# An attention and mixture-of-experts layer on one core: expert weights cut into seven blocks of 128 columns in five banks, and the second batch combined in groups of four tiles

## The chip, the cores and the metric

The kernel runs on one core of a Trainium2 chip. The metric is the device time of one execution in microseconds (us). Before the change it is 647.96 us, the median of three runs (647.68 to 648.48).

## The reference

Two layers on x of shape (2, 2048, 128): linear attention with the delta rule, then eight experts with two chosen for each token. Each is followed by a layer norm of input plus output.

```python
x = _layernorm(x + _L0_attn_ref(x, ...))
# _moe_forward, E = 8 experts, K = 2, capacity = int(2048 * 2 / 8 * 1.25) = 640
h1 = jnp.einsum('ebcm,emh->ebch', dispatch, w1)      # w1, w3: (8, 128, 448)
h3 = jnp.einsum('ebcm,emh->ebch', dispatch, w3)
expert_out = jnp.einsum('ebch,ehm->ebcm', jax.nn.silu(h1) * h3, w2)   # w2: (8, 448, 128)
final = jnp.einsum('ebcm,bsec->bsm', expert_out, combine_mask)
x = _layernorm(x + final)
```

## The kernel before, in words

The program is written out by hand, engine by engine, and ordered by semaphores; no scheduler moves anything. It has three stages.

1. **Attention**, up to about 352 us. It ends with each token scattered into the slots of its experts in HBM (`slots_in`), and the normed rows stored in HBM (`x1_store`). The change does not touch its order.
2. **Experts**: 16 units n, one for each of 8 experts in each of 2 batches (n from 8 on is the second batch). A unit has 640 tokens, taken as two halves of 320 (`HALF`). PE does three things for it, in this order:
   - `hidden(n)`: w1 and w3 times the tokens. The operands are split into a high and a low part, so that each product is three matmuls (high by high, high by low, low by high). Before, F = 448 is cut into four chunks of 112 (`FC, FW = 4, F // 4`). For each chunk and half, a group s of 8, PE runs 3 matmuls for w1 and 3 for w3. Group s uses the PSUM banks 2 + g and 4 + g with g = s % 2, so it must wait until the product of group s - 2 is out of them.
   - `flip(n + 1)`: the tokens of the next unit turned by 5 transposes.
   - `down(n)`: w2 times the gated product, 5 tiles of 128 tokens by 4 chunks; each of the 20 matmuls is float32 and shows as two records.
   
   ScalarE (`gates_of`, `turn`, `y_out`) takes Silu of w1's product (8 times a unit, into `hs`), makes the high part of the next unit's weights after groups 2 and 5 (`w_high`), makes the high part of the turned tokens, and copies the unit's result out. VectorE (`unit`) works out five small row numbers (`rows`), multiplies `hs` by w3's product into `hb` (`gated`, 8 times), makes the low parts (`w_low`, `x_low`). GpSimd (`send_back`) writes the unit's rows to `results` in HBM by 5 indirect transfers.
3. **Combining**: an output tile is x1 plus its two expert rows, each times its gate, then normed. `combine` does a pair of tiles at a time: loads by SP (`load_c`), four multiply-adds, `bn_stats`, `bn_aggr` and the variance on VectorE; GpSimd takes the root with a power (`c_rstd`); VectorE norms the pair (`normed`); SP stores it. The first batch's 8 pairs are put between the units of the second batch. The second batch's 8 pairs come when all units are done.

SP issues all of the transfers of stage 2 and 3 in program order: `load_unit(n + 2)` waits for `down(n)` to finish before it loads w2, and stands in the same queue as `load_c` and `store_c`.

Of the kernel before, what the change touches and what calls it, by code (L numbers as in the profile page):

```python
# [7 lines left out]
F32 = mybir.dt.float32  # L8
# [8 lines left out]
P = 128  # L17
# [4 lines left out]
FC, FW = 4, F // 4  # L22
# [10 lines left out]
EPS = 1e-5  # L33
SCALE = DK ** -0.5
# [80 lines left out]
def build(nc, x, xT, WkT, WqT, Wvb, Wg, Wo, norm_w, gateT, w1, w2, w3, out):  # L115
# [14 lines left out]
    with ctx:  # L130
        def sb(name, shape, dt=F32):
            return ctx.enter_context(nc.sbuf_tensor(name, shape, dt))

        def sem(name):
            return ctx.enter_context(nc.semaphore(name))
# [113 lines left out]
        w2s = sb("w2s", [FW, 2, FC, D])  # L249
# [3 lines left out]
        hs = sb("hs", [FW, 2, HALF])  # L253
        hb = sb("hb", [FW, 2, FC, CAP])
# [12 lines left out]
        yb = xk[:, 1, 12:14]  # L267
        rstd_c = sb("rstd_c", [P, 2])
# [114 lines left out]

        block = ctx.enter_context(nc.Block())
# [6 lines left out]
        def _(sp):  # L391
# [77 lines left out]
            def load_weights(n, e, par):  # L469
                wait(sp, wl_ready, 2 * (n - 1))  # L470
                for k, w in enumerate((w1, w3)):
                    sp.dma_start(w13[:, par, k, :], w[bass.ds(e, 1)].rearrange("o p f -> p (o f)")).then_inc(ew_ld[par], 16)
                wait(sp, y_mm, n - 1)
                sp.dma_start(w2s[:, par], w2[bass.ds(e, 1)].rearrange("o (c p) d -> p (o c) d", p=FW)).then_inc(w2_ld[par], 16)
# [55 lines left out]

            sp.wait_ge(y_back[0], 16 * CT * E)
            sp.wait_ge(y_back[1], 16 * CT * E)
            load_c(1, 0, 0)
            load_c(1, 1, 1)
            store_c(E - 1, 1)
            with sp.Fori(0, E // 2 - 1) as i:
                for par in range(2):
                    load_c(1, 2 * i + par + 2, par)
                    store_c(E + 2 * i + par, par)
            for par in range(2):  # L540
                store_c(NC - 2 + par, par)
            for par in range(2):
                sp.wait_ge(out_st[par], 16 * NC // 2)

        @block.tensor
        def _(pe):
# [274 lines left out]
            def flip(n, par):  # L821

                pe.wait_ge(xe_ld[par], 8 * n + 16 - 8 * par)
                wait(pe, xl_ready, 2 * n)
                for i in range(CT):
                    last = nc.tensor.transpose(ps[:, i // 4, P * (i % 4):P * (i % 4) + P], xe[:, par, i, 0:D], ident[:])
                last.then_inc(xeT_mm, 1)

            def hidden(n, par):
                pe.wait_ge(wl_ready, 2 * n + 2)  # L830
                pe.wait_ge(xl_ready, 2 * n + 2)
                for c in range(FC):
                    for g in range(2):
                        s = 2 * c + g
                        wait(pe, h_ready, 8 * n + s - 1)
                        cols = slice(HALF * g, HALF * g + HALF)
                        for k in range(2):
                            for t, (wp, xp) in enumerate(((w13h, xeTh), (w13h, xeTl), (w13l, xeTh))):
                                last = mm(ps[0:FW, 2 + 2 * k + g, 0:HALF], wp[:, par, k, FW * c:FW * c + FW],  # L839
                                          xp[:, par, cols], start=(t == 0), stop=(t == 2))  # L840
                        last.then_inc(h_mm, 1)

            def down(n, par):
                pe.wait_ge(h_ready, 8 * n + 8)
                pe.wait_ge(w2_ld[par], 8 * n + 16 - 8 * par)
                wait(pe, ye_ready, n)
                for i in range(CT):
                    for c in range(FC):
                        last = mm(ps[:, 6 + i // 4, P * (i % 4):P * (i % 4) + P], hb[:, par, c, P * i:P * i + P],  # L849
                                  w2s[:, par, c, :], start=(c == 0), stop=(c == FC - 1))  # L850
                last.then_inc(y_mm, 1)
# [18 lines left out]
            down(B * E - 1, 1)  # L870

        @block.scalar
        def _(act):
# [151 lines left out]
            def turn(n, par):  # L1025
                act.wait_ge(xeT_mm, n + 1)
                wait(act, h_mm, 8 * (n - 1))
                af(xeTh[:, par, 0:512], ps[:, 0, :], ACT.Copy).then_inc(xeT_ready, 1)
                af(xeTh[:, par, 512:CAP], ps[:, 1, 0:CAP - 512], ACT.Copy).then_inc(xeT_ready, 1)
# [12 lines left out]
            def w_high(n, par, k):  # L1042

                act.wait_ge(ew_ld[par], 2 * (8 * n + 16 - 8 * par))
                wait(act, h_mm, 8 * (n - 1))
                af(w13h[:, par, k, :], w13[:, par, k, :], ACT.Copy).then_inc(wh_ready, 1)
# [26 lines left out]

        @block.vector
        def _(dve):
# [8 lines left out]
            v.memset(minus_half[:], -0.5)  # L1084
            v.memset(avg[:], 1.0 / P)
# [223 lines left out]
            def gated(n, par, s):  # L1309
                dve.wait_ge(hs_ready, 8 * n + s + 1)  # L1310
                if s == 0:
                    wait(dve, y_mm, n - 1)
                c, g = s // 2, s % 2
                v.tensor_tensor(hb[:, par, c, HALF * g:HALF * g + HALF], ps[0:FW, 4 + g, 0:HALF], hs[:, g, :],  # L1314
                                ALU.mult).then_inc(h_ready, 1)
# [19 lines left out]
            def x_low(n, par):  # L1335

                for k, cols in enumerate((slice(0, 512), slice(512, CAP))):
                    dve.wait_ge(xeT_ready, 2 * n + k + 1)
                    v.tensor_tensor(xeTl[:, par, cols], ps[:, k, 0:cols.stop - cols.start],
                                    xeTh[:, par, cols].bitcast(F32), ALU.subtract).then_inc(xl_ready, 1)  # L1340
# [62 lines left out]
            combine(1, 0, 0)  # L1403
            normed(E, 0)
            combine(1, 1, 1)
            with dve.Fori(1, E // 2) as i:
                link.enter(i - 1, 8)
                for par in range(2):
                    normed(E + 2 * i + par - 1, 1 - par)
                    combine(1, 2 * i + par, par)  # L1410
            link.leave(E // 2 - 1)
            normed(NC - 1, 1)

        @block.gpsimd
        def _(pool):
# [90 lines left out]
            with pool.Fori(0, E // 2) as i:  # L1506
                for par in range(2):
                    c_rstd(E + 2 * i + par)
# [25 lines left out]
```

## Time and profile before

| | us |
|---|---|
| median of three runs | 647.96 |
| the profiled execution | 646.35 |
| its span, first to last instruction | 644.6 |
| PE busy | 521.4 (81%) |
| VectorE busy | 368.4 (57%) |
| ScalarE busy | 307.8 (48%) |
| GpSimd busy | 321.4 (50%) |

The span is 1.75 us shorter than the time of its own execution, and that execution is 1.61 us below the median. A busy share is an average over stages: PE has no work at all in the last 49 us.

### The profile page before, as it was taken

The numbers are of one execution on the slowest core, as the hardware profiler recorded it, in microseconds if no ns is written. First come the engines' busy times: TensorE is split into PE (matmuls) and PEld (weight loads), VectorE is DVE, ScalarE is ACT, GpSimd is POOL, SyncE is SP. The second block draws the span as 40 slices with busy tenths as digits, with TensorE's granted clock in tenths as the row PEclk, the third lists the DMA queues.
The fourth block names the chain that finished last, engine by engine and source line by source line (L and its number), as shares of the span: only waits on it lengthen the run. The fifth ranks groups of instructions, "written<-read, shape, count | busy, mean of one in ns | idle before, by whom it ended". The sixth has DMA issues, their size and how long they took to land.

```text
span 644.6 us, 19208 instructions
## 1 busy us (share of the span) xinstructions
PE 521.4 (81%) x6948; PEld 401.0 (62%) x6948; DVE 368.4 (57%) x1399; ACT 307.8 (48%) x820; POOL 321.4 (50%) x705
## 2 busy tenths in 40 slices
PE   6417999999999999999882599899999998998000
PEld 4205666666666666666651488888888887887000
DVE  4012477787767777777775244444446666664273
ACT  2214667677776776776653244433434444333000
POOL 2046657777777777778734023333334444333311
PEclk9967999999999999999977599999999999999655
DMA  7932223454432232333113322222235444330351
GB/s 216 397 47 32 32 29 54 116 122 96 102 80 39 52 57 50 55 56 57 39 32 108 98 77 93 85 84 84 87 115 155 145 136 120 116 97 29 89 148 52
DMA packets 137934, 59.25 MB, mean 92 GB/s; under 512 B 90752, under 2 KB 130176, under 8 KB 137856
## 3 DMA queue, kind: packets, MB, share of 16 engines
q1 hardware_dynamic: 131808, 43.45, 28.2%
q0 software_dynamic: 4608, 9.48, 4.5%
q10 hardware_dynamic: 1440, 5.28, 2.0%
q8 instruction: 48, 0.79, 0.5%
q14 instruction: 30, 0.25, 0.1%
HBM read 30.78 MB, written 27.40 MB: 90 GB/s over the span
## 4 chain that ended last, share of the span: by engine, by line
PE 68%; issue 8%; DVE 6%; ACT 5%; POOL 5%; DMA 3%; SPq 2%; ACTq 1%; POOLq 0%; DVEq 0%
PE ps L839 13%; PE ps L849 12%; DVE hb L1314 5%; PE ps L585 5%; PE ps L607 4%; ACT hs L1034 4%; PE ps L599 4%; PE ps L614 4%; PE ps L639 2%; PE ps L767 2%; PE ps L629 2%; PE ps L741 2%; PE ps L649 1%; PE ps L758 1%; PE ps L592 1%
## 5 line engine op out<-in xcount | busy, mean ns | idle before, releaser
L1488 POOL DMA_INDIRECT results<-xk,row x80 | 81.3, 1017 | 161.5 <-ACT xk L1040 126.2
L1314 DVE TENSOR_TENSOR hb<-ps,hs 112x320 f32<-112x320 f32 x128 | 62.8, 491 | 95.8 <-ACT hs L1034 93.5
L1446 POOL TENSOR_TENSOR prod<-a,xs 64x15 f32<-64x15 f32 (+7 forms) x240 | 64.0, 267 | 70.4 <-DVE xs L1190 52.9
L839 PE MATMUL ps<-xeTh,w13h 128*112 128x320 f32 x256 | 88.5, 346 | 9.5 <-DVE hb L1314 7.0
L1034 ACT ACTIVATE hs<-ps 112x320 f32<-112x320 f32 x128 | 56.1, 438 | 62.8 <-PE ps L839 54.3
L849 PE MATMUL ps<-w2s,hb 112*128 112x128 f32 x640 | 75.5, 277 | 9.8 <-DVE hb L1314 9.8
L849 PEld LDWEIGHTS ps<-w2s,hb 112*128 112x128 f32 x640 | 72.7, 192 | 13.4 <-DVE hb L1314 8.0
L1460 POOL DMA_INDIRECT slots_in<-x,slot x64 | 64.2, 1002 | 33.4 <-DVE gates L1272 16.6
L839 PE MATMUL ps<-xeTl,w13h 128*112 128x320 f32 x256 | 80.0, 312 | 0.0
L839 PE MATMUL ps<-xeTh,w13l 128*112 128x320 f32 x256 | 79.8, 312 | 0.0
L1447 POOL TENSOR_TENSOR xs<-xs,prod 64x15 f32<-64x15 f32 (+7 forms) x240 | 65.5, 273 | 18.8
L839 PEld LDWEIGHTS ps<-xeTh,w13h 128*112 128x112 f32 x256 | 45.3, 177 | 27.2 <-DVE hb L1314 22.0
L599 PE MATMUL ps<-y,xTs 128*128 128x512 f32 x64 | 35.9, 649 | 14.8 <-ACT y L885 14.8
L839 PEld LDWEIGHTS ps<-xeTl,w13h 128*112 128x112 f32 x256 | 45.6, 178 | 0.0
L839 PEld LDWEIGHTS ps<-xeTh,w13l 128*112 128x112 f32 x256 | 45.4, 177 | 0.0
L1039 ACT ACTIVATE xk<-ps 128x512 f32<-128x512 f32 x16 | 9.6, 598 | 74.4 <-PE ps L849 74.4
L607 PE MATMUL ps<-xTs,Nq 128*128 128x256 f32 x128 | 36.1, 408 | 8.3 <-ACT V L893 8.3
L585 PE MATMUL ps<-xTs,Mk 128*128 128x256 f32 x128 | 35.8, 406 | 3.5 <-ACT A L898 2.8
L614 PE MATMUL ps<-gq,xTs 128*128 128x512 f32 x64 | 33.8, 611 | 0.0
L607 PEld LDWEIGHTS ps<-xTs,Nq 128*128 128x128 f32 x128 | 24.1, 198 | 14.8 <-issue 11.9
L940 ACT ACTIVATE TT<-x32T 32x256 f32<-32x256 f32 x64 | 26.5, 414 | 13.1 <-DVE x L1136 12.4
L898 ACT ACTIVATE A<-ps 128x512 f32<-128x512 f32 x32 | 18.9, 597 | 21.8 <-PE ps L599 18.9
(187 smaller groups left out, 1029.4 us busy)
## 6 DMA issues: line engine op xcount, KB each, us to landing
w<-w SPq DMA_DIRECT2D x32, 224.0 KB, 3.7
slots_in<-zeros ACTq DMA_DIRECT2D x10, 516.0 KB, 8.5
xe<-slots_in SPq DMA_DIRECT2D x16, 322.5 KB, 3.3
results<-zeros SPq DMA_DIRECT2D x8, 512.0 KB, 4.1
xk<-results SPq DMA_DIRECT2D x32, 128.0 KB, 2.5
w2s<-w SPq DMA_DIRECT2D x16, 224.0 KB, 2.9
xTs<-xT SPq DMA_DIRECT2D x4, 512.0 KB, 6.0
xk<-x SPq DMA_DIRECT2D x4, 512.0 KB, 14.8
```

The costliest lines, as they stand in the source:

```text
L585: last = mm(ps[:, to, 256 * k:256 * k + 256].rearrange("p (b t) -> p b t", b=B), Mk[:, 2 * g + k, :], xTs[:, :, cols(n)], start=True, stop ...
L599: mm(ps[:, to, :], xTs[:, b, cols(n)], y[:, n % 3, b].rearrange("p h t -> p (h t)"), start=True, stop=True).then_inc(fill_mm, 1)
L607: last = mm(ps[:, to, 256 * k:256 * k + 256].rearrange("p (b t) -> p b t", b=B), Nq[:, 2 * g + k, :], xTs[:, :, cols(n)], start=True, stop ...
L614: mm(ps[:, to, :], xTs[:, b, cols(n)], gq[:, n % 2, b].rearrange("p h t -> p (h t)"), start=True, stop=True).then_inc(fill_mm, 1)
L839: last = mm(ps[0:FW, 2 + 2 * k + g, 0:HALF], wp[:, par, k, FW * c:FW * c + FW], xp[:, par, cols], start=(t == 0), stop=(t == 2))
L849: last = mm(ps[:, 6 + i // 4, P * (i % 4):P * (i % 4) + P], hb[:, par, c, P * i:P * i + P], w2s[:, par, c, :], start=(c == 0), stop=(c == ...
L1034: af(hs[:, s % 2, :], ps[0:FW, 2 + s % 2, 0:HALF], ACT.Silu).then_inc(hs_ready, 1)
L1314: v.tensor_tensor(hb[:, par, c, HALF * g:HALF * g + HALF], ps[0:FW, 4 + g, 0:HALF], hs[:, g, :], ALU.mult).then_inc(h_ready, 1)
L1446: link(g.tensor_tensor(pr_, bc(a16[:, j + 1:, j], 2, j + 1), bc(xs[:, 0, j, 0:j + 1], 1, m), ALU.mult))
L1447: link(g.tensor_tensor(xs[:, 0, j + 1:, 0:j + 1], xs[:, 0, j + 1:, 0:j + 1], pr_, ALU.subtract))
L1460: g.indirect_dma_start(out=xs_d[:, :], out_offset=bass.IndirectOffsetOnAxis(ap=to, axis=0), in_=x1[:, p % 2, j, k, :], in_offset=None).the ...
L1488: g.indirect_dma_start(out=y_d[b][:, :], in_=ye[:, par, i, :], in_offset=None, out_offset=bass.IndirectOffsetOnAxis(ap=row[:, par, i:i + 1 ...
```

## The change

It has two parts.

**Experts.** w1 and w3 lie side by side in one array `w13_in`: w1's 448 columns, then w3's last 64, then w3's first 384. That is 896 columns, or seven blocks of 128. Block 3 holds the last 64 columns of both w1 and w3. `hidden` now goes by token half: for each half, first block 3 alone, then the three pairs (w1 block, w3 block), 14 fills of 3 matmuls in all. The fills go round five banks, and each waits for the reader of the fill five before: ScalarE's Silu for a w1 block, VectorE's multiply for a w3 block or block 3. In block 3's group ScalarE reads partitions 0 to 63 and writes 64 to 127. `hb` and `w2s` are padded with zeros to four chunks of 128 (two memsets at the start). `down` starts once the first half is multiplied, and waits for the second before its third tile. The turned tokens' last 128 columns lie in bank 7, beside `down`'s last tile, hence one more wait before that tile; they are turned first on ScalarE and VectorE. w1 and w3 come in one transfer, w2 in two.

**Combining of the second batch.** x1's 2048 rows come to SBUF in one 1 MB transfer while the experts run. When all units are done, SP issues 8 loads of 4 tiles. VectorE takes four tiles at a time. ScalarE takes the root, as exp(-0.5 ln), and norms with a scale and a bias for each partition, one group behind. Four stores of 4 tiles follow. The first batch keeps the old way.

```diff
-FC, FW = 4, F // 4
+FC, FT = F // P, F % P
+HID = 2 * FC + 1
+HB = (1, 2, 3, 4, 5)
+XB, YB, REST = 0, 6, 7
+def chunks_of(s):
+    i, g = s % 4 - 1, s // 4
+    return (i, FC + 1 + i, g) if i >= 0 else (FC, None, g)
...
             def load_weights(n, e, par):
                 wait(sp, wl_ready, 2 * (n - 1))
-                for k, w in enumerate((w1, w3)):
-                    sp.dma_start(w13[:, par, k, :], w[bass.ds(e, 1)].rearrange("o p f -> p (o f)")).then_inc(ew_ld[par], 16)
+                sp.dma_start(w13[:, par].rearrange("p k f -> p (k f)"),
+                             w13_in[bass.ds(e, 1)].rearrange("o p f -> p (o f)")).then_inc(ew_ld[par], 16)
...
             load_slots(0, 0)
             load_slots(1, 1)
+            sp.dma_start(rows_l, x1_d[S:2 * S, :].rearrange("(t p) d -> p t d", p=P)).then_inc(rows_ld, 16)
...
             store_c(E - 2, 0)
+            store_c(E - 1, 1)
 
             sp.wait_ge(y_back[0], 16 * CT * E)
             sp.wait_ge(y_back[1], 16 * CT * E)
-            load_c(1, 0, 0)
-            load_c(1, 1, 1)
-            store_c(E - 1, 1)
-            with sp.Fori(0, E // 2 - 1) as i:
-                for par in range(2):
-                    load_c(1, 2 * i + par + 2, par)
-                    store_c(E + 2 * i + par, par)
+            for g in range(NP // LG):
+                for k in range(TOPK):
+                    sp.dma_start(res_l[:, k, tiles_of(g), :], y_d[1][k * S:(k + 1) * S, :]
+                                 .rearrange("(t p) d -> p t d", p=P)[:, tiles_of(g), :]).then_inc(res_ld[g], 16)
...
             def hidden(n, par):
                 pe.wait_ge(wl_ready, 2 * n + 2)
                 pe.wait_ge(xl_ready, 2 * n + 2)
-                for c in range(FC):
-                    for g in range(2):
-                        s = 2 * c + g
-                        wait(pe, h_ready, 8 * n + s - 1)
...
+                for s in range(8):
+                    c1, c3, g = chunks_of(s)
+                    cols = slice(HALF * g, HALF * g + HALF)
+                    for k, c in enumerate((c1, c3)):
+                        if c is None:
+                            continue
+                        fill = fill_of(s) + k
+                        old, m = (fill - 5, n) if fill >= 5 else (10 + fill if fill < 4 else 9, n - 1)
+                        group, first = filled_by(old)
+                        if first:
+                            wait(pe, hs_ready, 8 * m + group + 1)
+                        else:
+                            wait(pe, h_ready, 8 * m + group + 1)
+                        for t, (w_, x_) in enumerate(((wh, xeTh), (wh, xeTl), (wl, xeTh))):
+                            last = mm(ps[:, HB[fill % 5], 0:HALF], w_[:, P * c:P * c + P], x_[:, par, cols],
+                                      start=(t == 0), stop=(t == 2))
...
             def gate(n, s):
                 act.wait_ge(h_mm, 8 * n + s + 1)
-                wait(act, h_ready, 8 * n + s - 1)
-                af(hs[:, s % 2, :], ps[0:FW, 2 + s % 2, 0:HALF], ACT.Silu).then_inc(hs_ready, 1)
+                wait(act, h_ready, 8 * n + s - 3)
+                src, to = (slice(0, P), slice(0, P)) if s % 4 else (slice(0, FT), slice(FT, P))
+                af(hs[to, s % 4, :], ps[src, HB[fill_of(s) % 5], 0:HALF], ACT.Silu).then_inc(hs_ready, 1)
...
+            def normal(g):
+                act.wait_ge(scale_ready, g + 1)
+                for t in range(LG):
+                    rows = rows_l[:, LG * g + t, :]
+                    last = af(rows, rows, ACT.Identity, scale=rstd_l[:, g % 2, t:t + 1], bias=off_l[:, g % 2, t:t + 1])
+                last.then_inc(last_ready, 1)
+
+            nc.scalar.preload_act_table_set("natural_log_exp_and_others")
+            for g in range(NP // LG):
+                act.wait_ge(var_ready, g + 1)
+                wait(act, scale_ready, g - 1)
+                link(af(ln_l[:, g % 2], ve_l[:, g % 2], ACT.Ln))
+                af(rstd_l[:, g % 2], ln_l[:, g % 2], ACT.Exp, scale=-0.5).then_inc(rstd_ready, 1)
+                if g:
+                    normal(g - 1)
+            normal(NP // LG - 1)
```

How the rows of PE stand where a unit begins, in the last unit; L839 is the matmul of `hidden`, and `h_ready` counts VectorE's multiplies. Before:

```order
L839 MATMUL ps<-xeTh,w13h 112x320 [waits h_ready,xl_ready,wl_ready]
L839 MATMUL ps<-xeTl,w13h 112x320
L839 MATMUL ps<-xeTh,w13l 112x320
L839 MATMUL ps<-xeTh,w13h 112x320
...
L839 MATMUL ps<-xeTh,w13h 112x320 [waits h_ready]
```

Now, at the same place, with L908 as the matmul of `hidden` and `hs_ready` counting ScalarE's Silu:

```order
L908 MATMUL ps<-xeTh,w13h 128x320 [waits hs_ready,xl_ready,wl_ready]
L908 MATMUL ps<-xeTl,w13h 128x320
L908 MATMUL ps<-xeTh,w13l 128x320
L908 MATMUL ps<-xeTh,w13h 128x320 [waits h_ready]
...
L908 MATMUL ps<-xeTh,w13h 128x320 [waits hs_ready]
```

A wait stood ahead of every sixth matmul; now one stands ahead of every third, each on an older fill.

PE's rows between one unit's `hidden` and the next, at the last but one unit; L826 turns tokens, L849 is `down`. Before:

```order
L826 MATMUL ps<-ident,xe 128x128 [waits xl_ready,xe_ld1]
L826 MATMUL ps<-ident,xe 128x128 x4
L849 MATMUL ps<-w2s,hb 128x128 [waits ye_ready,w2_ld0,h_ready]
L849 MATMUL ps<-w2s,hb 128x128 x19
L839 MATMUL ps<-xeTh,w13h 112x320 [waits h_ready,xl_ready,wl_ready]
```

Now, with L884 for the turning and L922 for `down`:

```order
L884 MATMUL ps<-ident,xe 128x128 [waits ye_ready,xl_ready,xe_ld1]
L884 MATMUL ps<-ident,xe 128x128 x4
L922 MATMUL ps<-w2s,hb 128x128 [waits ye_ready,w2_ld0,h_ready]
L922 MATMUL ps<-w2s,hb 128x128 x7
L922 MATMUL ps<-w2s,hb 128x128 [waits h_ready]
L922 MATMUL ps<-w2s,hb 128x128 x7
L922 MATMUL ps<-w2s,hb 128x128 [waits xl_ready]
L922 MATMUL ps<-w2s,hb 128x128 x3
```

The wait for all 8 multiplies moved eight matmuls into `down`; its first wait is for the first four only.

SP's rows after the last unit's loads. Before (L489 and L492 load a pair's x1 and results, L497 stores a pair):

```order
L497 DMA result<-xk 128x2x128 [waits yo_ready] x2
L489 DMA xk<-x_store 128x2x128 [waits cve_ready,y_back1,y_back0]
L492 DMA xk<-results 128x2x128 x2
L489 DMA xk<-x_store 128x2x128 [waits cve_ready]
L492 DMA xk<-results 128x2x128 x2
L497 DMA result<-xk 128x2x128 [waits yo_ready]
```

Now (L591 loads four tiles of one of the two results, L595 stores four tiles, L550 stores a pair of the first batch):

```order
L550 DMA result<-xk 128x2x128 [waits yo_ready] x3
L591 DMA xTs<-results 128x4x128 [waits y_back1,y_back0]
L591 DMA xTs<-results 128x4x128 x7
L595 DMA result<-y 128x4x128 [waits last_ready] x4
```

The first batch's last store moved ahead of the loads, and the loads no longer wait on VectorE.

## Rows read from the trace of the kernel before

**Rows 1.** Busy time of each engine in one unit of the first batch

```profile
451.10:465.60 14.50, 13.26 (x95) 11.91 (x94) 6.58 (x17) 5.94 (x14) 5.19 (x5) 1.00 0.30 93
```

**Rows 2.** Who waited for whom, 377 to 480 us: total us, times, longest

```profile
PEld ps L839 <- DVE hb L1314: 10.1, 26, 0.6
```

**Rows 3.** Timeline of PE at the start of a unit: start, duration, what

```profile
480.26 0.31 PE L839 MATMUL ps<-xeTl,w13h 128*112 128x320 f32 x1
...
481.73 0.31 PE L839 MATMUL ps<-xeTh,w13l 128*112 128x320 f32 x1
...
482.29 0.41 PE L839 MATMUL ps<-xeTh,w13h 128*112 128x320 f32 x1 [0.25 <-DVE hb L1314]
...
482.54 0.31 PE L839 MATMUL ps<-xeTl,w13h 128*112 128x320 f32 x1
```

**Rows 4.** Timeline from the end of that unit's hidden into the next

```profile
488.50 0.31 PE L839 MATMUL ps<-xeTh,w13l 128*112 128x320 f32 x1
...
488.64 0.71 PE L826 MATMUL ps<-ident,xe 128*128 128x128 f32 x5
...
489.31 0.49 DVE L1314 TENSOR_TENSOR hb<-ps,hs 112x320 f32<-112x320 f32 x1 [0.50 <-ACT hs L1034]
...
490.04 4.70 PE L849 MATMUL ps<-w2s,hb 112*128 112x128 f32 x40 [0.69 <-DVE hb L1314]
...
494.50 0.39 PE L839 MATMUL ps<-xeTh,w13h 128*112 128x320 f32 x1
...
496.23 0.49 DVE L1314 TENSOR_TENSOR hb<-ps,hs 112x320 f32<-112x320 f32 x1
```

**Rows 5.** Timeline of PE in the first unit, at the lower clock

```profile
363.26 0.58 PE L839 MATMUL ps<-xeTh,w13h 128*112 128x320 f32 x1 [1.70 <-DVE xeTl L1339]
...
367.64 0.47 PE L839 MATMUL ps<-xeTl,w13h 128*112 128x320 f32 x1
...
367.90 0.35 PE L839 MATMUL ps<-xeTh,w13l 128*112 128x320 f32 x1
```

**Rows 6.** Timeline of SP's queue and VectorE, first pairs combined

```profile
489.81 0.38 SPq L489 DMA_DIRECT2D xk<-x_store  x1
...
493.10 0.81 SPq L472 DMA_DIRECT2D w<-w  x2
493.23 0.61 DVE L1357 SCALAR_TENSOR_TENSOR xk<-xk,gates 128x128 f32<-128x128 f32 x2 [2.33 <-DMA xk<-results]
```

**Rows 7.** Timeline of PE, the last unit's down

```profile
590.41 4.73 PE L849 MATMUL ps<-w2s,hb 112*128 112x128 f32 x40 [1.05 <-DVE hb L1314]
```

**Rows 8.** Timeline of the second batch's combining

```profile
603.02 0.73 POOL L1494 TENSOR_TENSOR rstd_c<-ve,minus_half 128x2 f32<-128x2 f32 x1
603.79 0.60 DVE L1372 TENSOR_SCALAR xk<-xk,mv,rstd_c 128x128 f32<-128x128 f32 x2 [10.67 <-POOL rstd_c L1494]
604.33 0.38 SPq L489 DMA_DIRECT2D xk<-x_store  x1
...
607.76 0.61 DVE L1357 SCALAR_TENSOR_TENSOR xk<-xk,gates 128x128 f32<-128x128 f32 x2 [3.37 <-DMA xk<-results]
...
609.06 0.49 DVE L1301 BATCH_NORM_STATS2 bst<-xk 128x6 f32<-128x128 f32 x2
609.65 0.25 DVE L1305 BATCH_NORM_AGGREGATE mv<-bst 128x2 f32<-128x6 f32 x2
...
637.46 0.60 DVE L1372 TENSOR_SCALAR xk<-xk,mv,rstd_c 128x128 f32<-128x128 f32 x2 [0.81 <-POOL rstd_c L1494]
```

**Rows 9.** Groups by line: count, busy us, mean ns of one, idle before

```profile
L1357 DVE SCALAR_TENSOR_TENSOR xk<-xk,gates 128x128 f32<-128x128 f32 x32 | 9.7, 345 | 5.7 <-DMA xk<-results 5.7
...
L987 ACT ACTIVATE e<-v,nm,rstd 128x8 f32<-128x8 f32 x32 | 12.2, 383 | 0.7 <-DVE nm L1243 0.7
L1029 ACT ACTIVATE xeTh<-ps 128x128 fp32r<-128x128 f32 x16 | 4.3, 271 | 0.0
L980 ACT ACTIVATE vl<-ve 128x2 f32<-128x2 f32 x16 | 3.3, 204 | 3.3 <-DVE ve L1228 2.9
```

More of the change, by code:

```diff
@@ L824, in flip @@
                 wait(pe, xl_ready, 2 * n)
+                wait(pe, ye_ready, n - 1)
                 for i in range(CT):
[L826 removed]
+                    at, cols = flipped(i // 4)
+                    last = nc.tensor.transpose(ps[:, at, cols.start + P * (i % 4):cols.start + P * (i % 4) + P],
+                                               xe[:, par, i, 0:D], ident[:])
                 last.then_inc(xeT_mm, 1)
@@ L846, in down @@
+            def down(n, par, ahead=True):
+                pe.wait_ge(h_ready, 8 * n + 4)
+                pe.wait_ge(w2_ld[par], 2 * (8 * n + 16 - 8 * par))
                 wait(pe, ye_ready, n)
                 for i in range(CT):
-                    for c in range(FC):
-                        last = mm(ps[:, 6 + i // 4, P * (i % 4):P * (i % 4) + P], hb[:, par, c, P * i:P * i + P],
-                                  w2s[:, par, c, :], start=(c == 0), stop=(c == FC - 1))
+                    if i == HALF // P:
+                        pe.wait_ge(h_ready, 8 * n + 8)
+                    if i == 4 and ahead:
+                        pe.wait_ge(xl_ready, 2 * n + 3)
+                    for c in range(FC + 1):
+                        last = mm(ps[:, YB + i // 4, P * (i % 4):P * (i % 4) + P], hb[:, par, c, P * i:P * i + P],
+                                  w2s[:, par, c, :], start=(c == 0), stop=(c == FC))
@@ L1402, in _, with offset @@
             normed(E - 1, 1)
[L1403 to L1412, printed above, removed]
+            def offset(g):
+                dve.wait_ge(rstd_ready, g + 1)
+                wait(dve, last_ready, g - 1)
+                v.scalar_tensor_tensor(out=off_l[:, g % 2], in0=mv_l[:, g % 2, :, 0], scalar=-1.0, in1=rstd_l[:, g % 2],
+                                       op0=ALU.mult, op1=ALU.mult).then_inc(scale_ready, 1)
+            dve.wait_ge(rows_ld, 16)
+            for g in range(NP // LG):
+                dve.wait_ge(res_ld[g], 16 * TOPK)
+                for k in range(TOPK):
+                    for t in range(LG * g, LG * g + LG):
+                        last = v.scalar_tensor_tensor(out=rows_l[:, t, :], in0=res_l[:, k, t, :],
+                                                      scalar=gates[:, 4 * t + 2 + k:4 * t + 3 + k], in1=rows_l[:, t, :],
+                                                      op0=ALU.mult, op1=ALU.add)
+                    link(last)
+                for t in range(LG):
+                    last = v.bn_stats(bst_l[:, t, :], rows_l[:, LG * g + t, :])
+                link(last)
+                apart(dve)
+                for t in range(LG):
+                    last = v.bn_aggr(mv_l[:, g % 2, t, :], bst_l[:, t, :])
+                link(last)
+                v.tensor_scalar(ve_l[:, g % 2], mv_l[:, g % 2, :, 1], EPS, None, ALU.add).then_inc(var_ready, 1)
+                if g:
+                    offset(g - 1)
+            offset(NP // LG - 1)
         @block.gpsimd
```

94 lines of the change are left out of this document (62 added, 32 removed).

## The prediction

> **What bounds the kernel now.** I read the busy time by stretches first, to see which engine each stage hangs on, then the waits, then the timeline of one unit from matmul to matmul. In a unit of the first batch PE is busy for 13.26 of 14.50 us and has the clock at 1.00 throughout, while VectorE has 6.58, ScalarE 5.94 and GpSimd 5.19 [rows 1]. PE's records overlap, though, so being busy hides small stalls. The waits show them: PE's weight loads stood still 26 times, 10.1 us in all, for VectorE's multiply to free a bank, in the seven units from 377 to 480 us [rows 2]. The timeline gives the pace without stalls: ten matmuls from 480.26 to 481.73, so 0.147 us each, start to start; after a wait the next one follows only 0.25 behind, so a wait costs a further 0.10 [rows 3]. Five transposes take 0.71, or 0.55 without the last record's tail, and `down` takes 4.46, from 490.04 to 494.50 [rows 4]. A unit without stalls would be 48 x 0.147 + 0.55 + 4.46 = 12.07.
>
> The 16 units run from 363.26 [rows 5] to 590.41 + 4.46 = 594.87 [rows 7], 231.6 us or 14.5 each. So about 2.4 us a unit is stall: roughly 0.8 before `down`, which starts at 490.04 though the transposes end at 489.35 [rows 4], and the rest inside `hidden`. After the last unit PE is idle and a serial chain of 49.7 us ends the span.
>
> **Fewer matmuls.** `hidden` goes from 48 to 42 matmuls of the same 320 columns: 42 x 0.147 = 6.17 in place of 7.06. `down` keeps 20 matmuls; 128 rows in place of 112 are taken at nothing, since the moving columns stay. The weights of `hidden` have 128 columns, not 112. No row has this kind of matmul with 128. Bounds: no cost, if the 320 moving columns set the pace; 0.147 x 128 / 112 = 0.168, if the weights set it. At the lower clock the same matmul has a pace of 0.26 [rows 5], near twice 0.147, as columns streamed would have it, so I take no cost.
>
> **Five banks.** From the start of a group's last matmul (488.50) VectorE's multiply is over at 489.80, 1.3 later, and ScalarE is done at about 489.3, 0.8 later [rows 4]. A w3 fill now has four fills and its own last matmul before its bank is asked for again, 13 x 0.147 = 1.9; a w1 fill has 10 x 0.147 = 1.5 after its pair's end. Both are longer than needed by over 0.5, and VectorE's and ScalarE's other work in between (making weight parts) is about as long, so waits become short or none. At the unit's start ScalarE must first copy out the last unit's result: the first multiply starts 1.73 after the unit (494.50 to 496.23) and ends at 2.22 [rows 4], and fill five is due at 15 x 0.147 + 0.10 = 2.3. I put 0.25 a unit for such touches.
>
> **The hand-over.** `down` needs only the first half's multiplies, done long before, so its wait goes. Its third tile is due 0.15 + 0.55 + 2/5 x 4.46 = 2.5 after `hidden`'s last matmul starts, against 1.3 for the last multiply; the turned tokens' parts are due at 4.3. A unit is 6.17 + 0.55 + 4.46 + 0.25 = 11.43. What hides ScalarE and VectorE is PE's 11.43 against 5.94 and 6.58 [rows 1]. In the second batch VectorE adds a pair's 0.60 and 2.3 [rows 8], 9.5 in all. There the root is ready 8.9 after a `down` ends (603.75 against 594.87) [rows 7, 8]; then 0.6 + 2.3 + 0.8 for the pair and the row numbers puts the next unit's first multiply at 12.6 - 11.43 = 1.2, before the 1.73 at which it is wanted. That slack is only 0.5.
>
> **What is late next.** Between batches the first pair hangs on the last indirect transfers of the first batch, which hang on GpSimd's pace and not on PE's. Unit 8 starts at 480.03; those transfers are in at 489.81, VectorE starts on the pair at 493.23 [rows 6] and reaches the next unit's first multiply at 496.23 [rows 4], 16.2 after the start. Unit 9 now starts at 11.43, so the multiply is 4.8 into it instead of 1.73: one stall of 3.0. The next weights, issued at 493.10 [rows 6], come late too, but no later than that.
>
> Unit 0 has the lower clock until 367.9 [rows 5]: 17 matmuls at 0.265 and 25 at 0.147, with the rest 4.5 + 3.7 + 0.25 + 0.55 + 4.46 = 13.5. Units 1 to 14 are 14 x 11.43 = 160.0, unit 15, without transposes, 10.9. With 3.0 the sum is 187.4, so the units give 231.6 - 187.4 = 44.2.
>
> The other edits there cost nothing on the path: the two memsets lie in VectorE's idle start, x1's 1 MB goes behind both of the first token loads in SP's queue, and the weights that it delays are wanted a unit later. One more issue a unit for w2 is covered by SP's idle time.
>
> **The combining.** Told on the old clock. The first batch's last pair is normed until 604.39, and SP now stores it (0.4) before the loads, which start at 604.85 in place of 604.33 [rows 8]. The old first pair's 384 KB took 3.43 until VectorE started; the new first group has 512 KB: between 3.43 and 3.43 x 512 / 384 = 4.6, and I take 4.0, so 608.85. Per group VectorE has eight multiply-adds; one lasts 0.345 and two 0.61 [rows 8, 9], so each further one 0.265, four 1.14, two rounds with their waits 2.34. Four statistics are at most twice 0.49, four aggregations at most twice 0.25 [rows 8], with gaps, the variance and the offsets 4.2. Later loads have 4.2 for 512 KB each, more than the 4.0 the first gets with its latency, so they hide. The last group's variance is there at 608.85 + 3 x 4.2 + 4.1 = 625.55. Then two roots' steps at 0.204 [rows 9], 0.5 with waits, and two groups of four norms on ScalarE, since the third group's come first. No row has such a norm: without operands from memory it is 0.27; a small instruction with both is 0.383 against 0.204 [rows 9], so at most 0.45. I take 0.36, 2.9 for eight, with 0.27 and 0.45 as the ends (2.2 and 3.6). The last group is ready at 628.95, against 637.46 + 0.60 = 638.06 now [rows 8]: 9.1. A last store of 256 KB in place of 128 takes back 0.5. The combining gives 8.6.
>
> By the Trainium skill's page "ScalarE: Activation LUTs", section "What ACT_TABLE_LOAD costs", an activation has 186 ns and 0.833 ns an element, each operand by pointer adds 93 ns, and neighbours overlap by 93 ns. By that a norm is an estimated 0.386, eight are 3.1, and the combining would give 8.4. The trace's 383 ns agrees with the page's 379.
>
> **Sum.** 44.2 + 8.6 = 52.8. The profiled execution is 646.35, so 593.5; it lies 1.6 under the median, which gives 595.2 for the median of runs. I say 595.
>
> **The rivals.**
> - *The weights set the pace* (0.168): 42 x 0.021 x 16 = 14 more, 609. For it: 0.147 is above half of 0.265. Against it: that is only a tenth. 7%.
> - *VectorE gets behind*: the slack of 0.5 in the second batch goes, or the weight parts fall on the freed banks. 0.4 to 0.8 a unit is 6 to 12, 601 to 607. 13%.
> - *The waits only move*: ScalarE's and VectorE's chain in `hidden` paces PE as before. Then 2.2 x 16 = 35 stay, 630. Against it: both are idle half the unit [rows 1]. 4%.
> - *The clock falls* (slower than before). If PE's small waits, now possible at each of 14 fills, and the 3.0 stall let its clock fall to 1.2 GHz, a unit is about 42 x 0.265 + 2 x 5.0 = 21, 10 more. It decides from 5.3 units' worth at that clock, since 52.8 / 10 = 5.3; with all units it would be some 750. Against it: the clock is 1.00 now with 2.4 of stall a unit [rows 1]. 3%. This is what the Trainium skill's "TensorE: Matmul & The Clock Gate", section "A second HAM failure mode: psum-queue depth-cycling", warns of: cycling through banks, PE pauses often enough that the clock swings. The trace speaks against it here, with four banks in turn and 1.00.
>
> **How the numbers follow.** The forecast has 70%; a better one (no stall between batches, 0.1 less a unit, 590 or under) 3%. Its own range is 589 to 601: down by the 3.0, 0.1 x 16 and the combining's ends of 1.3, up by 0.3 a unit. Taking in most of VectorE's case gives 588 to 606; what is outside has 18%. A measurement of this kernel can tell 0.2% from no change. Faster by more than that 96%, within it 1%, slower 3%.
>
> **What would show it.** Units in the profile after: 11.4 between two starts, a matmul pace of 0.147, `down` right behind the transposes, few waits of PE's loads. Unit 9 about 3 longer. VectorE's groups 4.2 apart at the end, 8 loads issued in one run. The prediction is wrong if the pace is near 0.168, if PE's loads wait for VectorE for over 0.5 a unit, or if the clock leaves 1.00 between units.

## The result: 588.6 us, below the range

Median 588.62 us (583.84 to 597.58, 10 runs) against 647.77 for the kernel before beside it. The ratio is 0.9067, interval 0.9029 to 0.9106; times 647.77 that is 587.3, 0.7 under the range's lower end of 588 and 7.7 under the forecast of 595. The profiled execution took 584.93, with a span of 583.2. Some executions are slow ones, some per cent longer whatever the kernel: the ratios leave them out (one of the ten here, 597.58), and of the profiles below only that of "before, GpSimd loop written out" is of one.

Busy times of the profile after: PE 492.2 us (84%), VectorE 364.2, ScalarE 316.2, GpSimd 316.2. One unit of the first batch, as in [rows 3, 4], in the timeline of PE: start, duration, what.

```profile
407.15 0.39 PE L908 MATMUL ps<-xeTh,w13h 128*128 128x320 f32 x1
...
413.32 0.31 PE L908 MATMUL ps<-xeTh,w13l 128*128 128x320 f32 x1
413.46 0.71 PE L884 MATMUL ps<-ident,xe 128*128 128x128 f32 x5
414.01 4.63 PE L922 MATMUL ps<-w2s,hb 128*128 128x128 f32 x40
418.39 0.39 PE L908 MATMUL ps<-xeTh,w13h 128*128 128x320 f32 x1
```

Nothing waits. The chain of work that ended last has only PE here, unit after unit: 42 matmuls, 5 transposes, 40 records of `down`.

```profile
385.05 6.15 PE ps L908 x42
391.20 0.55 PE ps L884 x5
391.75 4.47 PE ps L922 x40
396.22 6.16 PE ps L908 x42
```

6.15 over 42 is 0.146 a matmul: 128 weight columns cost what 112 did. A unit is 11.17 in the first batch (11.25 in two of them), and 11.18 to 11.52 in the second, where VectorE also combines pairs. Unit 9, the second after the turn of the batches, is the exception. In the same timeline, with VectorE, ScalarE and SP's queue (compare [rows 6]):

```profile
458.78 4.63 PE L922 MATMUL ps<-w2s,hb 128*128 128x128 f32 x40
...
465.01 0.47 SPq L521 DMA_DIRECT2D w<-w_in  x1
...
465.59 0.62 DVE L1455 SCALAR_TENSOR_TENSOR xk<-xk,gates 128x128 f32<-128x128 f32 x2 [5.12 <-DMA xk<-results]
...
469.28 0.41 PE L908 MATMUL ps<-xeTh,w13h 128*128 128x320 f32 x1 [3.67 <-DVE hb L1411]
...
469.59 0.58 ACT L1121 ACTIVATE w13h<-w 128x448 fp32r<-128x448 f32 x1 [3.43 <-DMA w<-w_in]
...
475.43 4.63 PE L922 MATMUL ps<-w2s,hb 128*128 128x128 f32 x40
```

From `down` to `down` it is 16.65. PE stands 3.67 us behind the first pair's work on VectorE, and ScalarE 3.43 for weights that SP issued behind that pair's loads. Then the clock is low: TensorE's granted clock has two levels here, 0.50 (1.2 GHz) and 1.00 (2.4 GHz), and values between them are a mean over the stretch. The stretches' columns are length, then each engine's busy time, the granted clock before the last two:

```profile
470.00:472.00 2.00, 2.00 (x10) 2.00 (x10) 1.45 (x4) 1.04 (x3) 1.67 (x3) 0.55 1.04 307
472.00:474.00 2.00, 2.00 (x11) 2.00 (x9) 0.89 (x3) 0.90 (x2) 0.44 (x1) 0.60 0.69 265
```

The combining, which answers to [rows 7, 8]:

```profile
542.86 4.63 PE L922 MATMUL ps<-w2s,hb 128*128 128x128 f32 x40
...
556.12 0.60 DVE L1470 TENSOR_SCALAR xk<-xk,mv,rstd_c 128x128 f32<-128x128 f32 x2 [7.77 <-POOL rstd_c L1609]
557.23 6.65 SPq L591 DMA_DIRECT2D xTs<-results  x8
561.33 2.31 DVE L1513 SCALAR_TENSOR_TENSOR y<-xTs,gates,y 128x128 f32<-128x128 f32 x8 [4.61 <-DMA xTs<-results]
...
565.15 2.31 DVE L1513 SCALAR_TENSOR_TENSOR y<-xTs,gates,y 128x128 f32<-128x128 f32 x8
...
576.65 0.17 DVE L1524 TENSOR_SCALAR ve_l<-mv_l 128x4 f32<-128x4 f32 x1
...
577.20 3.17 ACT L1153 ACTIVATE y<-y,off_l,rstd_l 128x128 f32<-128x128 f32 x8
```

Groups are 3.9 apart, and the last norm ends at 580.37. The span ends 2.83 later. Before, it ended 6.54 after the last norm (638.06 to 644.6) [rows 8]. SP's waits at the very end, total us, times, longest, in the kernel before:

```profile
SPq L130 <- PEq L130: 4.4, 1, 4.4
```

and in the kernel after:

```profile
SPq L160 <- PEq L160: 0.2, 1, 0.2
```

**Where the 8.6 us between the forecast of 593.5 for the profiled execution and its 584.93 lie.**

| term | forecast | measured | gives |
|---|---|---|---|
| start of unit 0 | 363.26 | 360.90 | 2.4 |
| 16 units | 187.4 | 186.4 | 1.0 |
| last down to VectorE's first multiply-add | 14.0 | 14.0 | 0 |
| four groups | 16.7 | 15.5 | 1.2 |
| roots and eight norms | 3.4 | 3.55 | -0.15 |
| last norm to the end of the span | 7.04 | 2.83 | 4.2 |

A minus sign marks what took longer than forecast.

### The profile page after: what moved, and what is told of

It is laid out like the page before. It is cut to its first block, busy times and chain, and to the rows that moved or that the text cites. A ratio compares the mean times of both kernels' runs of the same rounds, so it can differ in the third digit from the quotient of the medians.

```text
span 583.2 us, 18904 instructions
## 1 busy us (share of the span) xinstructions
PE 492.2 (84%) x6852; PEld 390.3 (67%) x6852; DVE 364.2 (62%) x1385; ACT 316.2 (54%) x845; POOL 316.2 (54%) x697
## 4 chain that ended last, share of the span: by engine, by line
PE 73%; DVE 6%; POOL 6%; DMA 6%; issue 5%; ACT 2%; SPq 1%; ACTq 1%; POOLq 0%; DVEq 0%
PE ps L908 13%; PE ps L922 9%; PE ps L663 6%; PE ps L641 5%; PE ps L670 5%; PE ps L655 5%; POOL results L1603 3%; DMA a_diag<-A 2%; PE ps L695 2%; PE ps L823 2%; PE ps L685 2%; PE ps L739 2%; PE ps L797 2%; PE ps L705 2%; PE ps L814 2%
## 5 line engine op out<-in xcount | busy, mean ns | idle before, releaser
L1411 DVE TENSOR_TENSOR hb<-ps,hs 128x320 f32<-128x320 f32 (+1 forms) x128 | 62.7, 491 | 44.0 <-ACT hs L1109 42.0
L908 PE MATMUL ps<-xeTh,w13h 128*128 128x320 f32 x224 | 72.4, 323 | 5.5 <-DVE hb L1411 3.7
L922 PE MATMUL ps<-w2s,hb 128*128 128x128 f32 x640 | 74.1, 275 | 0.0
L922 PEld LDWEIGHTS ps<-w2s,hb 128*128 128x128 f32 x640 | 72.8, 192 | 0.0
L1109 ACT ACTIVATE hs<-ps 128x320 f32<-128x320 f32 (+1 forms) x128 | 55.8, 436 | 28.7 <-PE ps L908 25.8
L908 PE MATMUL ps<-xeTh,w13l 128*128 128x320 f32 x224 | 70.3, 314 | 0.0
L908 PE MATMUL ps<-xeTl,w13h 128*128 128x320 f32 x224 | 70.2, 313 | 0.0
L908 PEld LDWEIGHTS ps<-xeTh,w13h 128*128 128x128 f32 x224 | 43.4, 194 | 7.0 <-DVE hb L1411 4.8
L908 PEld LDWEIGHTS ps<-xeTl,w13h 128*128 128x128 f32 x224 | 43.3, 194 | 0.0
L908 PEld LDWEIGHTS ps<-xeTh,w13l 128*128 128x128 f32 x224 | 43.2, 193 | 0.0
L663 PEld LDWEIGHTS ps<-xTs,Nq 128*128 128x128 f32 x128 | 24.1, 198 | 14.4 <-issue 11.5
```

The costliest lines, as they stand in the source:

```text
L663: last = mm(ps[:, to, 256 * k:256 * k + 256].rearrange("p (b t) -> p b t", b=B), Nq[:, 2 * g + k, :], xTs[:, :, cols(n)], start=True, stop ...
L908: last = mm(ps[:, HB[fill % 5], 0:HALF], w_[:, P * c:P * c + P], x_[:, par, cols], start=(t == 0), stop=(t == 2))
L922: last = mm(ps[:, YB + i // 4, P * (i % 4):P * (i % 4) + P], hb[:, par, c, P * i:P * i + P], w2s[:, par, c, :], start=(c == 0), stop=(c == ...
L1109: af(hs[to, s % 4, :], ps[src, HB[fill_of(s) % 5], 0:HALF], ACT.Silu).then_inc(hs_ready, 1)
L1411: v.tensor_tensor(hb[rows_, par, c, HALF * g:HALF * g + HALF], ps[rows_, at, 0:HALF], hs[rows_, s % 4, :], ALU.mult).then_inc(h_ready, 1)
```

## The experiments

In the table, "from unit 0" is from the start of unit 0's first matmul to the end of the span, "closing" from the last norm's end to that of the span, both in the profiled execution. "Ratio" is to the kernel before run beside it, with its interval.

| kernel | ratio | from unit 0 | closing |
|---|---|---|---|
| before | 1 | 281.3 | 6.54 |
| after | 0.9067 (0.9029 to 0.9106) | 222.3 | 2.83 |
| experts only | 0.9339 (0.9256 to 0.9422) | 237.7 | 6.51 |
| combining only | 0.9821 (0.9751 to 0.9890) | 268.4 | 2.80 |
| four banks | 0.9236 (0.9171 to 0.9301) | 231.5 | 2.80 |
| down waits for all | 0.9270 (0.9192 to 0.9348) | 234.5 | 2.82 |
| weights first | 0.9080 (0.9009 to 0.9150) | 220.3 | 2.76 |
| pair inside | 0.9056 (0.8984 to 0.9129) | 224.2 | 2.77 |
| both | 0.9004 (0.8927 to 0.9081) | 218.3 | 2.74 |
| both, last group on VectorE | 0.9011 (0.8979 to 0.9043) | 218.0 | 3.71 |
| before, GpSimd loop written out | 0.9964 (0.9910 to 1.0017) | 281.7 | 6.56 |
| before, VectorE loop written out | 0.9984 (0.9958 to 1.0010) | 280.3 | 6.58 |
| after, late GpSimd instruction | 0.9158 (0.9109 to 0.9207) | 225.7 | 7.41 |
| before, last root on ScalarE | 0.9976 (0.9939 to 1.0012) | 277.8 | 3.08 |

### The two parts apart

The diff of the first is the shown one without the combining, that of the second the combining alone.

> The change without its combining: the kernel after's experts, the second batch combined in pairs as before. Theory 1 (the gain is the sum of two parts, and the closing goes with the old combining): units as in the kernel after, 11.2 us each and 186 in all, so the ratio is (647.8 - 45) / 647.8 = 0.930, and from the last norm to the end of the span it is 6.5 us again, as before. Theory 2 (the closing of 6.5 in the kernel before and of 2.8 in the kernel after, and the attention stage's 2.4 us less, are chance of one execution): the closing lies anywhere between 2.8 and 6.5, whatever the combining, and the units may start anywhere from 360.5 to 363.5.

> The combining alone, on the kernel before's experts. Theory 1: from the last down's end to the end of the span 36 us in place of 49.7, so 13.8 less (10.1 in the work and 3.7 in the closing, which is 2.8 again): ratio 0.979. Theory 2: the closing is chance, so 8.5 to 14 us less, 0.979 to 0.987, with the closing at any value between 2.8 and 6.5. A third possibility, that the 1 MB load of x1 ahead of the second unit's weights costs time with the old experts, would show as a first or second unit longer than 14.4.

Units are 11.17 in the one and 14.2 to 14.6 in the other, whose second unit takes 14.22 as in the kernel before, so the load of x1 costs nothing there. The experts save 43.6 us from unit 0 on, the combining 12.9, together 56.5 against 59.0 for the whole. Of the other 2.5 us, 1.2 lie in unit 0, whose matmuls stay longer at the lower clock (9.17 us to its `down` in the first kernel against 8.35 in the kernel after, 11.80 in the second against 11.43 in the kernel before), and 0.9 in unit 9 (17.35 from `down` to `down` against 16.65, and 14.53 against 14.3). The closing stays with the combining: 6.51 with the old one, 2.80 with the new, and 2.74 to 2.83 in every kernel that has the new combining unaltered. So theory 1 holds for it, and it is not chance. The start of unit 0 is: 363.06 and 370.20 here, and 358.76 to 370.20 over all fourteen profiled executions. Two stand for the pattern. The third store of the inverses in SP's queue, in the kernel before:

```profile
79.81 0.59 SPq L421 DMA_DIRECT2D inv<-xs  x1
```

and in the kernel with the combining only:

```profile
86.68 0.59 SPq L442 DMA_DIRECT2D inv<-xs  x1
```

It is 6.9 later there, and unit 0 is as much later, though the change has not touched the order of that stage. The stretch before shows why. In the kernel before and in the one with the combining only:

```profile
60.00:80.00 20.00, 19.95 (x386) 13.10 (x386) 10.04 (x32) 13.26 (x34) 14.10 (x49) 1.00 0.25 30
```

```profile
60.00:80.00 20.00, 18.99 (x178) 11.45 (x178) 7.29 (x25) 8.27 (x21) 11.78 (x41) 0.66 0.19 22
```

PE is busy nearly throughout in both, but at the lower clock it does 178 matmuls where it did 386. The three executions whose clock stays at the lower level until about 74 us are the three that start unit 0 latest (369.76 to 370.20); those at 1.00 from 60 us on start it by 363.63. Why the clock rises early in one execution and late in another is not shown.

### The fifth bank and the early start

```diff
-HB = (1, 2, 3, 4, 5)
+HB = (1, 2, 3, 4)
...
-                        old, m = (fill - 5, n) if fill >= 5 else (10 + fill if fill < 4 else 9, n - 1)
+                        old, m = (fill - 4, n) if fill >= 4 else ((12, 13, 10, 11)[fill], n - 1)
...
```

> The kernel after with its 14 fills going round four banks instead of five, each waiting for the reader of the fill four before. If the fifth bank is what takes the stalls out of hidden: the fifth fill now waits for the first multiply, some 0.4 to 0.6 us a unit at its start, and more where VectorE makes weight parts, so 7 to 12 us slower than the kernel after (about 595 to 600). If the finer waits (each bank by its own reader, every third matmul) are what does it, four banks are within 2 us of five.

```diff
-                pe.wait_ge(h_ready, 8 * n + 4)
+                pe.wait_ge(h_ready, 8 * n + 8)
...
-                    if i == HALF // P:
-                        pe.wait_ge(h_ready, 8 * n + 8)
```

> The kernel after with down's first matmul waiting for all eight multiplies again, as before. If the early start is worth what the timeline says: VectorE's last multiply ends 1.3 us after hidden's last matmul starts and down is due 0.7 after it, so 0.6 to 0.8 us a unit, 10 to 13 us slower than the kernel after. Rival: the stall is made up by shorter waits in the next unit, under 4 us in all.

Both as expected in the total. Four banks: 9.2 us more from unit 0, units of 11.88 in place of 11.17, and the stall is where it was expected, at the fifth fill (0.25 idle, 0.4 late and the following matmul 0.1 late):

```profile
410.38 0.30 PE L908 MATMUL ps<-xeTh,w13l 128*128 128x320 f32 x1
410.93 0.42 PE L908 MATMUL ps<-xeTh,w13h 128*128 128x320 f32 x1 [0.25 <-DVE hb L1411]
411.19 0.31 PE L908 MATMUL ps<-xeTl,w13h 128*128 128x320 f32 x1
```

Full wait before `down`: 12.2 more, units of 12.11, so 0.94 a unit where 0.6 to 0.8 was expected. In the total, unit 9 takes 1.8 of it back: its clock stayed at 1.00 in this execution, and it took 14.86. The chain shows the hand-over that the change took off the path:

```profile
415.04 0.45 ACT hs L1107
415.49 0.02 issue
415.51 0.50 DVE hb L1409
416.01 0.23 issue
416.24 4.70 PE ps L920 x40
```

So of the 3.2 us that a unit of the first batch lost (14.4 to 11.17), six matmuls are 6 x 0.146 = 0.9, the early start 0.94, the fifth bank 0.7. The remaining 0.7 would be the new order and the finer waits, by difference and not tried alone; each share was measured with the others in place.

### Unit 9

Weights first: SP issues unit 10's w1 and w3 before it waits for the first batch's rows. Pair inside: VectorE's first pair is worked into unit 9. (Both diffs are cut to the lines that move something.)

```diff
             load_unit(E + 1, 1, 1)
+            load_w13(E + 2, 2, 0)
 
             sp.wait_ge(y_back[0], 16 * CT * E // 2)
...
-            load_unit(E + 2, 2, 0)
+            load_weights(E + 2, 2, 0, first=False)
+            load_slots(E + 2, 0)
```

```diff
-            combine(0, 0, 0)
-            unit(E + 1, 1)
+            unit(E + 1, 1, between={1: lambda: weighted(0, 0, 0), 3: lambda: moments(yb).then_inc(cve_ready, 1)})
```

> The kernel after with one transfer moved: SP issues the weights of unit 10 before it waits for the first batch's results, not behind the first two pairs' loads. In the kernel after unit 9 takes 16.8 us against 11.2: 3.8 of waiting for the first multiply behind the first pair, then more. Theory L (late weights: ScalarE stood 3.4 us on them and held the next Silu): unit 9 falls to about 15, 1 to 2 us less. Theory C (the rest is the clock, which fell to 1.2 GHz after the 3.8 us stall): unit 9 stays within 0.5 of 16.8.

> The kernel after with VectorE's work on the first pair moved into unit 9: the multiply-adds after that unit's second multiply, the statistics after its fourth. Theory L: unit 9's first multiplies come in time, but the late weights hold ScalarE until about 6.9 us into the unit, so a stall of 2 to 3.5 us stays: unit 9 at 13 to 15. Theory C: without the 3.8 us stall the clock stays at 1.00 and unit 9 is about 11.5.

> Both edits of the two kernels before. With the weights early and the pair inside, neither a late transfer nor VectorE holds PE: unit 9 at 11.3 to 12.3, the clock at 1.00, and 4.5 to 5.5 us less than the kernel after, a ratio to it of about 0.991. If something else holds unit 9, it stays over 13.

From `down` to `down` unit 9 takes 16.65 in the kernel after, 14.47 with the weights first, 17.89 with the pair inside, 12.72 with both. Weights first: 2.2 less, which theory L had forecast as 1 to 2. But PE still stood 3.03 for the pair, and the clock stayed at 1.00 in this execution:

```profile
470.00:475.00 5.00, 2.12 (x14) 2.13 (x15) 4.39 (x17) 1.73 (x4) 3.78 (x5) 1.00 0.78 226
475.00:480.00 5.00, 5.00 (x43) 4.99 (x42) 4.21 (x12) 2.52 (x6) 1.27 (x2) 1.00 0.38 136
```

So this run does not tell the two theories apart. One further below does, which has the kernel after's order of transfers and of the pair ("after, late GpSimd instruction"; its one extra instruction comes after the last norm). In its execution too the clock held, with the weights late as before:

```profile
471.27 0.42 PE L908 MATMUL ps<-xeTh,w13h 128*128 128x320 f32 x1 [3.34 <-DVE hb L1411]
...
471.96 0.58 ACT L1121 ACTIVATE w13h<-w 128x448 fp32r<-128x448 f32 x1 [3.47 <-DMA w<-w_in]
```

```profile
470.00:476.00 6.00, 4.73 (x34) 4.72 (x35) 4.99 (x14) 3.13 (x7) 4.10 (x4) 1.00 0.96 324
```

Its unit 9 takes 14.78, 0.3 more than with the weights first, and 1.9 less than in the kernel after. So some 1.9 of the 2.2 us are the clock, as theory C had it, and not the weights; whether sending them first helped to keep the clock up, one execution can't say.

Pair inside alone missed both expectations (13 to 15, and 11.5): PE's stall only moved behind the weights, and the clock fell anyway.

```profile
473.74 0.58 ACT L1121 ACTIVATE w13h<-w 128x448 fp32r<-128x448 f32 x1 [4.51 <-DMA w<-w_in]
474.69 0.64 PE L908 MATMUL ps<-xeTh,w13h 128*128 128x320 f32 x1 [3.36 <-ACT hs L1109]
```

With both, the two long stalls are gone: 12.72, so 1.5 us over a plain unit is left, where 11.3 to 12.3 was expected, with two waits of 0.19 and 0.77 for VectorE. So two late things stood side by side, and the weights cost time only once the pair is out of the way. The low clock came on top in some executions. How long PE stood does not decide it alone: after 3.34 us the clock held above, and with four banks it fell after 3.25:

```profile
473.56 0.44 PE L908 MATMUL ps<-xeTh,w13h 128*128 128x320 f32 x1 [3.25 <-DVE hb L1411]
```

```profile
474.00:476.00 2.00, 2.00 (x10) 2.00 (x9) 0.91 (x3) 0.90 (x2) 1.49 (x2) 0.50 0.96 278
```

Both edits together are 4.0 us less from unit 0, where 4.5 to 5.5 was expected, and part of the 4.0 is the clock. The intervals of the ratios overlap those of the kernel after, so that is read from the profile and not from the times.

### What ends the span

```diff
-            with pool.Fori(0, E // 2) as i:
+            for i in range(E // 2):
                 for par in range(2):
                     c_rstd(E + 2 * i + par)
```

> The kernel before with GpSimd's last loop of powers written out as 8 powers. The closing of the kernel before is 6.5 us from the last norm, of which the profile puts 4.4 down to a queue of PE, and the kernel after's is 2.8. Theory F (GpSimd leaves a loop just before the end and must fetch its next instructions): the closing falls to about 2.8, 3.7 us less. Theory N (the closing belongs to the execution, not to the loop): it stays between 2.8 and 6.5 without order, and the time within 0.3% of the kernel before.

Theory F falls: 6.56. So does theory N, since the closing is 6.51 to 6.58 in all four kernels with the old combining and all its roots on GpSimd, whether a loop is written out or not. The next ones change which engine's work is late. The last group on VectorE, on top of both edits at unit 9:

```diff
-            offset(NP // LG - 1)
+            g = NP // LG - 1
+            dve.wait_ge(rstd_ready, g + 1)
+            for t in range(LG):
+                rows_t = rows_l[:, LG * g + t, :]
+                last = v.tensor_scalar(rows_t, rows_t, mv_l[:, g % 2, t, 0:1], rstd_l[:, g % 2, t:t + 1],
+                                       ALU.subtract, ALU.mult)
+            last.then_inc(last_dve, 1)
```

> The kernel with both edits at unit 9 (weights first, pair inside), and the last group of four tiles normed on VectorE by mean and root, beside the third group's norms on ScalarE. In the kernel after the last group's root is there at 577.29 and its last norm ends at 580.37. VectorE needs about 1.2 us for four, so its last norm ends near 578.6, together with ScalarE's. If the closing depends only on the last store, the span is 1.5 to 2 us shorter than that of the kernel with both edits for the same start of the units. Theory D (VectorE, when its own last work is late, needs 6 to 6.5 us to its end): the closing from the last work is about 6, and the span 1 to 2 us longer instead.

Its last norm comes 1.4 us sooner (31.1 after the last unit's copy out starts, against 32.6), but the two last stores now follow each other, and the closing is 3.71: 0.5 us sooner in all from that copy, where 1.5 to 2 were expected. Theory D falls: VectorE's last work is at 577.50 and the end at 581.6, 4.1 later.

VectorE's loop of pairs in the kernel before, written out:

```diff
-            with dve.Fori(1, E // 2) as i:
-                link.enter(i - 1, 8)
+            for i in range(1, E // 2):
                 for par in range(2):
...
-            link.leave(E // 2 - 1)
```

> The kernel before with VectorE's last loop of three double pairs written out. Theory D in its form with the loop (leaving a loop just before the end is what takes long): the closing falls from 6.5 to 3 or 4. If the loop does not matter, 6.5 again and the same time.

6.58: the loop does not matter either.

```diff
                     c_rstd(2 * i + par)
+            pool.wait_ge(last_ready, NP // LG)
+            pool.wait_ge(crstd_ready, E)
+            g.tensor_tensor(rstd_c[:], mv_l[:, 0, 0, :], minus_half[:], ALU.mult)
```

> The kernel after with one small GpSimd instruction (a multiply of two numbers a partition, its result unused) after the last norm. Theory P (GpSimd's end takes some 7 us from its own last work: 637.42 to 644.6 in the kernel before, while in the kernel after its last work is 27 us before the end): the closing goes from 2.8 to about 7.5, and 4.5 to 5 us slower than the kernel after. Theory D: nothing changes, 2.8 and the same time.

This makes the closing 7.41, and the time 0.9158 of before in place of 0.9067, 5.9 us more. (From unit 0 it is 3.4 more, as unit 9 was 1.9 shorter in this execution.) Its last rows and its wait:

```profile
581.07 0.19 POOL L1623 TENSOR_TENSOR rstd_c<-mv_l,minus_half 128x2 f32<-128x2 f32 x1 [24.55 <-ACT y L1153]
```

```profile
SPq L160 <- PEq L160: 4.8, 1, 4.8
```

One instruction of 0.19 us on GpSimd costs 4.6 us of closing. The other way round, in the kernel before:

```diff
+            nc.scalar.preload_act_table_set("natural_log_exp_and_others")
+            act.wait_ge(cve_ready, NC)
+            act.wait_ge(crstd_ready, NC - 1)
+            link(af(vl[:], ve[:], ACT.Ln))
+            af(rstd_c[:], vl[:], ACT.Exp, scale=-0.5).then_inc(crstd_ready, 1)
...
-            with pool.Fori(0, E // 2) as i:
-                for par in range(2):
-                    c_rstd(E + 2 * i + par)
+            for c in range(E, NC - 1):
+                c_rstd(c)
```

> The kernel before with the root of its very last pair, and of no other, on ScalarE (exp of -0.5 ln, with the table loaded ahead) in place of GpSimd's power. Theory P (the span cannot end before some 7.2 us after GpSimd's last work): GpSimd's last work is now one pair, 3.8 us, earlier, at about 45.1 us after the last down starts in place of 47.0 from its end; so the closing from the last norm falls from 6.5 to about 3, bound then by the last store (2.8) or by GpSimd (633.7 + 7.2 = 640.9 on the old clock against a last norm near 637.9), and the time is about 3.5 us less, 0.5%. If the closing is not GpSimd's, 6.5 again.

The closing is 3.08, the wait for PE's queue 1.0, and the median 642.40 against 646.15 (the ratio's interval still holds 1). GpSimd's last row:

```profile
632.73 0.69 POOL L1500 TENSOR_TENSOR rstd_c<-ve,minus_half 128x2 f32<-128x2 f32 x1 [3.18 <-DVE ve L1313]
```

That ends at 633.42, and the span at 640.6, 7.18 later. In the kernel before it is 637.42 to 644.6, 7.18 too; with VectorE's loop written out 634.48 to 641.7, 7.22; with GpSimd's written out 7.19; with the experts only 7.14; with the late instruction 581.26 to 588.4, 7.14. Theory P holds in both directions: the span ends some 7.2 us after GpSimd's last work, or 2.8 after the last norm where a single store follows it, whichever is later. Where those 7.2 us go no row shows; the profile names a queue of PE, which had been idle for 45 us.

## Why the prediction was wrong

The likeliest case came true in its main mechanisms. The time left the range by 0.7 us, because a term that the prediction took as unchanged, the end of the span, was not, and the other misses that did not cancel lay on the same side.

- **The combining (the failed step).** The forecast gave it 8.6 us and the profiled execution shows 13.8, from 49.7 after the last `down` to 35.9. The step compared the last norms (628.95 against 638.06) and took what follows them as unchanged but for 0.5 for a larger store, so 7.04, without a reason; it is 2.83. The 6.54 after the last norm was not the store's: it hung on GpSimd's power, which the change removes. That is 4.2 of the 5.2. The row of SP's 4.4 us wait was there to be read in the kernel before, and went unread. The other 1.2 us is VectorE's group, 3.9 where bounds of twice a pair gave 4.2.
- **Fewer matmuls.** Right: the pace is 0.146 with 128 columns, so the rival in which weights set the pace is out.
- **Five banks, the hand-over.** Right in place. The 0.25 a unit for touches was nil in the first batch: 11.17 against 11.43, which would be 3.6 us over 14 units.
- **What is late next.** The stall came where it was put and for the reason given: PE stood 3.67 us. Unit 9 was 5.5 us longer instead of 3.0, because the low clock came on top; in the execution where it held, it was 3.6 longer. The weights were forecast to be late "but no later than that", and were: ScalarE got them 0.3 us after PE had moved on, which cost 0.3 at most (14.78 against 14.47).
- **The sum of the units.** Units 1 to 14 were forecast at 163.0 us and took 163.0. That is luck: the 3.6 too much for plain units is made up by 2.5 too little for unit 9 and by 1.1 by which the other units, most of them of the second batch, exceed 11.17 in sum. The 1.0 that is left comes from unit 0 (12.8 for 13.5) and unit 15 (10.6 for 10.9).
- **VectorE in the second batch.** The slack of 0.5 nearly held: units 10 to 14 take 11.18 to 11.52, at most 0.35 over the first batch, and in the 72 us from 475 PE's weight loads wait three times for VectorE, 0.8 us in all.
- **The roots and norms.** 3.55 against 3.4. A norm with both operands from memory takes 3.17 / 8 = 0.396, between 0.27 and 0.45. The Trainium skill's "ScalarE: Activation LUTs", section "What ACT_TABLE_LOAD costs", gives an estimated 0.386, which was nearer than the 0.36 taken from rows.
- **The clock.** The prediction gave as a sign of being wrong that the clock leaves 1.00 between units. It did so once after unit 0's start, in unit 9, after a stall of 3.67 us, and not at all in the execution with the late GpSimd instruction. It did not fall from small pauses: it is 1.00 from 364.3 to 458.7 us and from 475 to 547 us, with five banks in turn. The Trainium skill's "TensorE: Matmul & The Clock Gate", section "A second HAM failure mode: psum-queue depth-cycling", tells of a kernel that cycles through banks and whose short pauses make the clock swing; this trace, with 1.00 in those stretches, does not show that here.
- **The start of unit 0.** 2.4 us of the profiled execution's 8.6 are luck of that execution: unit 0 starts anywhere from 358.76 to 370.20 us. The range took in bounds of the change alone, and none of this spread.

## What to carry to other kernels

Read the end of the span as a term of its own: which engine finished last is not enough, it matters when GpSimd did. Where a matmul chain waits on its readers, count for each bank the matmuls between its last use and its next against the readers' latency; here that forecast a plain unit to 0.3 us. When a pipeline gets faster, look at the transfers queued behind one that keeps its old time. Before a gain is put down to an edit, compare the granted clock of the two executions in that stretch.

## What was not expected of the hardware

- The span ended 7.14 to 7.22 us after GpSimd's last instruction in six kernels where that was late, even for an instruction of 0.19 us, and 2.74 to 2.83 after the last norm where GpSimd was done long before and one store was left.
- After 3.67 us without a matmul TensorE ran mostly at 1.2 GHz (granted 0.55 and 0.60), and after 3.25 us in another kernel's execution too (0.50); after 3.34 and 3.03 us in two others it kept 2.4 GHz (1.00). With the same order of work up to there, unit 9 took 16.65 us in one of these executions and 14.78 in another.
- The start of the experts' stage varied by 11 us between executions (358.76 to 370.20 us). In the two compared the gap was there by 87 us, with a granted clock of 0.66 against 1.00 from 60 to 80 us.
